# Key/value setup between the tiles of the first norm, a mix product on two engines, six buffers and six kept blocks for |W2|, one scale product for layer 1

## The diff under test

Five edits. The folding of key and value matrices is split and placed between norm tiles (TensorE after tiles 9 and 13, VectorE at pairs 6 and after 7), and VectorE's order of statistics and evacuations is shifted by one pair. Odd mix products go to VectorE, even ones stay on GpSimd. The sums over W2 use six staging buffers in place of three (the three new ones wait for the attention states), and the last six blocks are not loaded again: they are the first six that are made ternary. The attention's last steps come at blocks 0 to 2 of the FFN loop and not at 1, 3 and 5. Layer 1 keeps three blocks in the same way, and takes its three scales from one product with three columns. Five of the loads of x for the epilogue wait until the kept blocks have been used.

```diff
-        SOFF = (Y, Y + 4096, YT + 6 * 2048, XB, XB + 4096)
-        stg = [at("stage%d" % k, SOFF[k], [128, 1024], F32) for k in range(5)]
+        SOFF = (Y, Y + 4096, YT + 6 * 2048, XB, XB + 4096, YT, YT + 2 * 2048, YT + 4 * 2048)
+        stg = [at("stage%d" % k, SOFF[k], [128, 1024], F32) for k in range(8)]
...
+        KEEP = 6
+        SLOT = {}
+        for i in range(J):
+            SLOT["a2", i] = (0, 1, 2, 5, 6, 7)[i % 6]
+        for T in range(KEEP, J):
+            SLOT["t2", T] = (3, 4, 2, 0, 1)[(T - KEEP) % 5]
+        for i in range(32):
+            SLOT["a1", i] = i % 3
+        for b in range(3, 32):
+            SLOT["t1", b] = 2 if b == 3 else b % 2
...
 # loads (sync engine), the first use of a buffer
+                if pk is None:
+                    if k < 2:
+                        e.wait_ge(s_xt, 16)
+                    elif k == 2:
+                        e.wait_ge(s_ab1, 16)
+                    elif k < 5:
+                        e.wait_ge(s_f1, J)
                     else:
-                        e.wait_ge(s_f1, J)
+                        e.wait_ge(s_stb, G)
...
 # TensorE, in the loop over norm tiles t
+                if t == 9:
+                    e.wait_ge(s_kvin, 16)
...
+                    m.then_inc(s_su, 1)
+                if t == 13:
+                    e.wait_ge(s_d0, 1)
...
+                    m.then_inc(s_su, 1)
...
-                    for k in range(2, 5):
-                        scale(4, WN[k], k)
-                        e.wait_ge(s_scd, k + 1)
+                    scale(4, scl[:, 2:5], 2)
+                    e.wait_ge(s_scd, 3)
...
 # VectorE, norm
+            for q in range(8):
+                stat(2 * q)
                 if q:
-                    evac(2 * q - 2)
+                    nmr(q - 1)
+                stat(2 * q + 1)
+                if q >= 2:
+                    evac(2 * q - 4)
                 if q == 4:
                     e.tensor_copy(owb[:], owf[:])._wait_ge(s_owin, 16).then_inc(s_ow, 1)
+                if q == 6:
+                    setup_a()
+            nmr(7)
+            evac(12)
+            setup_b()
             evac(14)
...
 # VectorE, mix
+            def mix_a(n):
+                a, c = n // DC, n % DC
+                if n == 1:
+                    e.wait_ge(s_ev, 8)
+                    e.wait_ge(s_eva, 8)
+                else:
+                    e.wait_ge(s_xs, n - 1)
+                e.tensor_scalar(mixt[1][:], X[(a + 2) % G][:, c, :], gsig[:, c:c + 1], None, Alu.mult).then_inc(s_mtd, 1)
...
             for n in range(32):
                 a, c = n // DC, n % DC
+                if n % 2 == 0:
+                    mix_a(n + 1)
                 mix_b(n)
...
             for p in range(J):
                 clip1(p)
-                if p in (1, 3, 5):
-                    post(G - 1, (p - 1) // 2)
-                absw(16 + p, p, s_abs2)
+                if p < 3:
+                    post(G - 1, p)
+                absw(16 + p, ("a2", p), s_abs2)
...
 # GpSimd
-            for n in range(32):
+            for n in range(0, 32, 2):
                 mix_a(n)
...
-            for i in range(8):
+            for i in range(3):
+                xload(i)
+            e.wait_ge(s_td, KEEP)
+            for i in range(3, 8):
                 xload(i)
```

More of the change, by code:

```diff
@@ L141, in build_core @@
         WN = ("w1", "w2", "dt", "x", "f")
-        wsum = {n: scl[:, 4 * i:4 * i + 1] for i, n in enumerate(WN)}
-        wscl = {n: scl[:, 4 * i + 1:4 * i + 2] for i, n in enumerate(WN)}
-        wrec = {n: scl[:, 4 * i + 2:4 * i + 3] for i, n in enumerate(WN)}
+        wsum = {n: scl[:, i:i + 1] for i, n in enumerate(WN)}
+        wscl = {n: scl[:, 8 + i:9 + i] for i, n in enumerate(WN)}
+        wrec = {n: scl[:, 16 + i:17 + i] for i, n in enumerate(WN)}
         hcar, pcar, mcar = car[:, 0:8], car[:, 8:16], car[:, 16:24]
@@ L160, in build_core @@
         s_w1in = [sem("w1_in%d" % k) for k in range(8)]
-        s_S = [sem("stage_in%d" % k) for k in range(5)]
+        s_S = [sem("stage_in%d" % k) for k in range(8)]
         s_spill, s_xback = sem("xn_spilled"), sem("xn_back")
@@ L167, in build_core @@
         s_tp, s_ev, s_eva = sem("ln1_tr"), sem("ln1_evac_dve"), sem("ln1_evac_act")
-        s_mt, s_xs, s_sq, s_kvm = sem("mix_half"), sem("mix_made"), sem("mix_sq"), sem("kv_mm")
+        s_mtp, s_mtd, s_xs, s_sq, s_kvm = sem("mix_half_pool"), sem("mix_half_dve"), sem("mix_made"), sem("mix_sq"), sem("kv_mm")
         s_am, s_dp, s_stb = sem("attn_act"), sem("attn_dve"), sem("states_bf")
@@ L186, in build_core, with w2_block, l1_block, tern_src @@
         blk = E(nc.Block())
[L189 to L198, removed]
+        KEEP = 6
[8 more added lines that the diff above has]
+            SLOT["t1", b] = 2 if b == 3 else b % 2
+        LOADS = list(SLOT)
+        CNT = {k: 16 * len([q for q in LOADS[:n + 1] if SLOT[q] == SLOT[k]]) for n, k in enumerate(LOADS)}
+        PREV = {k: ([q for q in LOADS[:n] if SLOT[q] == SLOT[k]] or [None])[-1] for n, k in enumerate(LOADS)}
+        def w2_block(T):
+            return J - KEEP + T if T < KEEP else T - KEEP
+        def l1_block(i):
+            return i + 3 if i < 29 else i - 29
+        def tern_src(T):
+            if T < J:
+                return ("a2", J - KEEP + T) if T < KEEP else ("t2", T)
+            b = T - J
+            return ("a1", 29 + b) if b < 3 else ("t1", b)
         def l1_kind(b):
@@ L242, in _ @@
                 e.dma_start(out=w1all[:, 4096 * i:4096 * (i + 1)], in_=w1p[:, i * 4096:(i + 1) * 4096]).then_inc(s_w1in[i], 16)
[L243 to L247, removed]
+            for key in LOADS:
+                kind, i = key
+                k = SLOT[key]
+                pk, q = PREV[key] or (None, 0)
+                if pk is None:
+                    if k < 2:
+                        e.wait_ge(s_xt, 16)
+                    elif k == 2:
@@ L248, in _ @@
                         e.wait_ge(s_ab1, 16)
-                    elif k < 2:
-                        e.wait_ge(s_xt, 16)
-                    else:
-                        e.wait_ge(s_f1, J)
-                else:
[L254 to L264, removed]
@@ L265, in _ @@
-                i = r % 32
-                src = (w2p if r < 64 else l1p)[:, i * 1024:(i + 1) * 1024]
+                    elif k < 5:
+                        e.wait_ge(s_f1, J)
+                    else:
+                        e.wait_ge(s_stb, G)
+                elif pk == "a2":
+                    if q >= J - KEEP:
+                        e.wait_ge(s_td, q - (J - KEEP) + 1)
+                    else:
+                        e.wait_ge(s_abs2, q + 1)
+                elif pk == "t2":
+                    e.wait_ge(s_td, q + 1)
+                elif pk == "a1":
+                    if q >= 29:
+                        e.wait_ge(s_td, J + q - 29 + 1)
+                    elif act_abs(q):
+                        e.wait_ge(s_absa, n_abs(q, True))
+                    else:
+                        e.wait_ge(s_absd, n_abs(q, False))
+                else:
+                    e.wait_ge(s_td, J + q + 1)
@@ L267, in _ @@
+                if kind == "a2":
+                    src = w2p[:, i * 1024:(i + 1) * 1024]
+                elif kind == "t2":
+                    src = w2p[:, w2_block(i) * 1024:(w2_block(i) + 1) * 1024]
+                elif kind == "a1":
+                    src = l1p[:, l1_block(i) * 1024:(l1_block(i) + 1) * 1024]
+                else:
+                    src = l1p[:, i * 1024:(i + 1) * 1024]
                 e.dma_start(out=stg[k][:], in_=src).then_inc(s_S[k], 16)
@@ L285, in _ @@
                 m.then_inc(s_tp, 1)
[L286 to L297, removed]
+                if t == 9:
+                    e.wait_ge(s_kvin, 16)
+                    for h in range(2):
+                        for c in range(DC):
+                            m = e.matmul(ps[0:N, 128 + h:129 + h], kvs[:, h * 512 + c * N:h * 512 + (c + 1) * N], lnb[:, c:c + 1],
+                                         start=(c == 0), stop=(c == DC - 1))
+                    m.then_inc(s_su, 1)
+                if t == 13:
+                    e.wait_ge(s_d0, 1)
+                    for h in range(2):
+                        for c in range(DC):
+                            m = e.matmul(ps[:, h * N:(h + 1) * N], onesf[:], kvs[:, h * 512 + c * N:h * 512 + (c + 1) * N],
+                                         start=(c == 0), stop=(c == DC - 1))
+                    m.then_inc(s_su, 1)
             for a in range(G):
@@ L315, in _, with scale @@
                     e.matmul(bank(kb + 3)[0:N, :], oned[:], sqx[n % 2][:], start=st, stop=sp)._wait_ge(s_sq, n + 1).then_inc(s_kvm, 1)
-            def scale(b, n, k):
-                e.matmul(ps[:, 512 * b:512 * b + 1], onesf[:], wsum[n], start=True, stop=True)._wait_ge(s_sum, k + 1).then_inc(s_scm, 1)
-            scale(3, "w1", 0)
+            def scale(b, cols, k):
```

(110 more changed lines are left out.)

2 lines of the change are left out of this document (removed).

## What the kernel has to compute

```python
xn = _layernorm(x)                                             # first norm
# layer 0, attention (N = 64 states, 1024 features)
x_cat   = concatenate([xn[:, shift:], xn[:, :-shift]])         # shift: half of the sequence
x_shift = x_cat * g + xn * (1 - g)                             # the mix; g: sigmoid of the gates
x_norm  = layernorm(x_shift) * ln_w + ln_b
k, v    = x_norm @ key_w.T, x_norm @ value_w.T
wkv     = exp(-exp(time_first) * k) * v
states  = scan(states * exp(time_decay) + wkv);  s = states @ output_w.T
# layer 0, FFN with ternary weights, W1 [4096, 1024], W2 [1024, 4096]
T(w)    = clip(round(w / max(mean(abs(w)), 1e-8)), -1, 1)
ffn     = gelu(xn @ T(W1).T + b1) @ T(W2).T + b2
x       = x + s * silu(ffn)
# layer 1: norm, then three ternary products (W_dt, W_x, weight), each with its own scale
# from mean(abs(w)); a scan over the tokens; x = x + s * silu(...)
```

## Where the time went without the edit

| | |
|---|---|
| time, median of 3 runs | 1097.65 us (1096.82 to 1098.31) |
| the profiled execution | 1094.83 us |
| its span, slowest core | 1093.3 us |
| PE (TensorE) busy | 822.3 us, 75% |
| DVE (VectorE) busy | 694.6 us, 64% |
| ACT (ScalarE) busy | 653.4 us, 60% |
| POOL (GpSimd) busy | 117.7 us, 11% |
| chain that ended last | PE 33%, issue 24%, DVE 16%, ACT 13%, DMA 9% |
| W2 blocks, from issue to landing | 5.9 us, median of 64 |

### Profiler output for the unedited kernel

How to read it: one execution, slowest core, us unless ns; L and a number is a source line. 1 busy time by engine, 2 the same in 40 slices (tenths; PEclk the granted TensorE clock), 3 DMA queues, 4 the chain that set the end, 5 groups by cost and what they waited for, 6 DMA issues and landing times.

```text
span 1093.3 us, 11858 instructions; the slowest of 8 cores (1080.3 to 1093.3 us)
## 1 busy us (share of the span) xinstructions
PE 822.3 (75%) x3907; PEld 384.4 (35%) x3978; DVE 694.6 (64%) x1160; ACT 653.4 (60%) x831; POOL 117.7 (11%) x134
## 2 busy tenths in 40 slices
PE   2356567789778678778799999999999998358660
PEld 1242222334334333323345444434544443233220
DVE  5647677734556446767753268885326888629994
ACT  5748896767558555565458545545854554455661
POOL 0029710000200000100110001111000111000000
PEclk9999999999889888889999999999999999559985
DMA  8991168698567544444330002223000222100211
GB/s 251 344 345 59 43 164 292 215 309 286 158 217 220 172 147 95 135 145 126 81 112 1 1 10 49 48 58 68 1 1 10 49 49 58 38 1 10 27 22 19
DMA packets 32907, 121.32 MB, mean 111 GB/s; under 512 B 4496, under 2 KB 4752, under 8 KB 31568
## 3 DMA queue, kind: packets, MB, share of 16 engines
q1 hardware_dynamic: 22832, 93.30, 26.7%
q0 software_dynamic: 10016, 27.27, 12.1%
HBM read 102.73 MB, written 17.83 MB: 110 GB/s over the span
## 4 chain that ended last, share of the span: by engine, by line
PE 33%; issue 24%; DVE 16%; ACT 13%; DMA 9%; SPq 2%; POOL 2%; DVEq 0%; ACTq 0%; POOLq 0%
PE ps L366 13%; PE ps L330 10%; PE ps L427 5%; DMA stage<-w2p 5%; DMA stage<-l1p 3%; DMA w1f<-w1p 2%; ACT hq L839 2%; DVE l_c L622 2%; ACT L860 2%; DVE l1q L587 2%; SPq L235 1%; DVE l_c L657 1%; DVE absc L591 1%; PE ps L340 1%; ACT x1n L899 1%
## 5 line engine op out<-in xcount | busy, mean ns | idle before, releaser
L366 PE MATMUL ps<-xslot,l1q 128*128 128x512 bf16 x1006 | 246.8, 405 | 45.3 <-ACT l_gt L968 23.1
L330 PE MATMUL ps<-xslot,w1q 128*128 128x512 bf16 x994 | 240.9, 392 | 26.5 <-DVE w1q L581 19.3
L340 PE MATMUL ps<-hq,w2q 128*128 128x512 bf16 x750 | 168.2, 379 | 0.8
L366 PEld LDWEIGHTS ps<-xslot,l1q 128*128 128x128 fp8e4 x1024 | 103.2, 103 | 183.8 <-issue 82.3
L330 PEld LDWEIGHTS ps<-xslot,w1q 128*128 128x128 fp8e4 x1024 | 98.7, 100 | 146.8 <-issue 51.1
L839 ACT ACTIVATE hq<-ps,vp 128x512 bf16<-128x512 f32 x128 | 87.5, 693 | 80.1 <-PE ps L330 79.8
L340 PEld LDWEIGHTS ps<-hq,w2q 128*128 128x128 fp8e4 x768 | 75.1, 98 | 90.7
L1002 POOL DMA_DIRECT2D outT<-l_c x32 | 28.2, 881 | 637.3 <-DVE l_c L661 637.3
L591 DVE TENSOR_REDUCE absc<-stage 128x1 f32<-128x1024 f32 x56 | 67.7, 1213 | 42.0 <-DMA stage<-l1p 27.5
L959 ACT ACTIVATE l_al<-l_al 128x512 f32<-128x512 f32 x32 | 20.2, 630 | 122.5 <-DVE l_al L629 122.5
L833 ACT ACTIVATE stage<-stage,scl 128x1024 int32<-128x1024 f32 x64 | 72.0, 1142 | 29.5 <-DMA stage<-w2p 17.7
(11 more groups left out here) (163 smaller groups left out, 1277.6 us busy)
## 6 DMA issues: line engine op xcount, KB each, us to landing
stage<-w2p SPq DMA_DIRECT2D x64, 512.0 KB, 5.9
stage<-l1p SPq DMA_DIRECT2D x64, 512.0 KB, 4.6
w1f<-w1p SPq DMA_DIRECT2D x8, 2048.0 KB, 39.9
outT<-l_c POOLq DMA_DIRECT2D x33, 256.0 KB, 4.8
xtile<-x SPq DMA_DIRECT2D x16, 512.0 KB, 15.8
xring<-xT POOLq DMA_DIRECT2D x27, 256.0 KB, 4.3
outT<-xring POOLq DMA_DIRECT2D x27, 256.0 KB, 3.1
xnspill<-xslot POOLq DMA_DIRECT2D x1, 1024.0 KB, 5.5
```

The source lines that it names most:

```text
L330: m = e.matmul(bank(b), w1q[p][:, c * 128:(c + 1) * 128], X[g][:, c, :], start=(c == 0), stop=(c == DC - 1))
L340: m = e.matmul(bank(b), w2q[j][:, c * 128:(c + 1) * 128], hq[j][:], start=(j == 0), stop=(j == J - 1))
L366: m = e.matmul(bank(w), l1q[4 * c + w][:, d * 128:(d + 1) * 128], src[:, d, :], start=(d == 0), stop=(d == DC - 1))
```

## Measured

Faster: a run takes 2.5% less time than it did.

The changed kernel took 1070.14 us (median of 4 runs) against 1097.24 us for the kernel before: the ratio is 0.9747, with a 95% interval of 0.9715 to 0.9779. That is 24 to 31 us faster (1097.24 times one minus the ends of the interval). Forecast were 1065 us, 1050 to 1080. One of the four runs of the changed kernel was in a slower state of the chip (1087.89 us, two cores at a lower granted clock), and the ratio leaves it out.

The account below looks back on a forecast made before the run. No single engine sets the pace where the change acts; a chain passing from engine to engine does. Savings of 11 + 2 + 10 + 5 + 4 = 32 us lead to 1065 us, range 1050 to 1080.

Parts of the forecast that it names:

- Setup moved between norm tiles: Between first norm and first mix step: all but GpSimd's first product of the 13.30 us moves between norm tiles; 11 us off.
- Mix product on two engines: Mix stage: sixteen products of 0.5 us move to DVE, which at some 50 us replaces POOL as limit; 2 us off.
- Six buffers for the sums over W2: Layer 0's first FFN product: DVE's 14.3 us of waits for W2 blocks mostly go; 10 us off.
- some microseconds: Early in layer 0's first FFN product: cost of blocks 3 to 5 not loading before the attention states are done.
- Six kept blocks of W2: End of layer 0's first FFN product: kept blocks cover the chain's 7.09 us wait for the first reloaded block; 5 us.
- Layer 1, one scale product and three kept blocks: Layer 1's start: one scale product saves 2 us, kept blocks about 2 more; the fourth block still comes in; 4 us.
- the gain would last to the end: After the changed stages: they follow each other on the chain and PE's own pace comes after, so the gain should last.
- The sum of 32 us: Whole kernel: 11 setup, 2 mix, 10 six buffers, 5 kept blocks and 4 layer 1 give 32 us off.
- The strongest way to a slower kernel: DVE stretches the mix by 15 us and deeper |W2| loads run no faster: about 1101 us; slower given 0.03.

## Afterwards

### Why the prediction was right, and which terms were off

The forecast was 1065 us, within 1050 to 1080, and the changed kernel took 1070.14 us. The main cause of the measured 27 us is that two waits left the chain between engines. One is the setup of the key and value matrices: it stood alone between the norm and the mix, a gap of 13.29 us that is now 2.06 us on every core. With the setup alone put back behind the norm the kernel took 1083.54 us, which is 0.9841 of the time before, where the whole change gave 0.9747; that is 10.3 us. The other is the supply of W2 blocks: with three buffers and three kept blocks in place of six the kernel took 1082.52 us, ratio 0.9839, which is 10.1 us. Most of the rest is layer 1's start (4.4 us) and the mix (1.55 us), both read from the traces alone. The mechanism was right in the setup and in the six buffers. The terms were not all of the right size, and the stages below are given as the median of the eight cores of a profiled run, with the slowest core beside it.

- **Setup moved between norm tiles: forecast 11 us, measured 11.23 us in the gap on every core and about 10.3 us of the time.** The step holds. TensorE and VectorE had room in the norm, where ScalarE was busy nearly all the time in its last third, and the norm did not get longer (63.7 us before, 63.8 after). The row of the kernel before, from 44 us to the end of the norm, with busy times of TensorE, its weight loads, VectorE, ScalarE and GpSimd, then clock, DMA share and GB/s:

```profile
44.00:65.20 21.20, 7.55 (x64) 6.58 (x64) 7.19 (x19) 20.02 (x23) 0.00 (x0) 1.00 1.01 348
```

- **Mix product on two engines: forecast 2 us, measured 1.55 us (0.45 on the slowest core).** The size was about right and the reason was not. The prediction said that VectorE would take GpSimd's place as the limit with some 50 us of work. It did not get there: its work stayed at 42.0 us, since sixteen products of 0.54 us came in (8.0 us in fifteen of them) while the 32 sums fell from 30.3 to 23.4 us. No engine's sum of work sets the length of this stage (ScalarE's 46.7 us are the most, of 56.5). Shortening ten of ScalarE's sums over W1, which leaves the scale of W1 wrong, took 3.3 us off it, a second buffer for GpSimd's products 0.3 us, both together 6.6 us. Then it took 49.2 us, of which VectorE worked 42.9 and waited 5.1 before its sums. That the slowest core shows only 0.45 us is chance: its granted clock fell to 0.50 in the last 3.4 us of the stage, as on three others of the eight cores.
- **Six buffers for the sums over W2: forecast 10 us, measured 8.1 us (6.45 on the slowest core).** The mechanism holds and the price of the start was too low. The prediction called the wait of three of the six buffers for the attention states "some microseconds"; VectorE waited 10.2 us for blocks 3, 5 and 6 on the slowest core. All loads that had been held back were issued when the states were done, together with three loads of x, and block 6 landed 16 us later. With those buffers released one attention group earlier the waits were 1.5 us, the stage 67.80 us instead of 75.24, and the kernel took 1064.53 us, ratio 0.9673. That also shows that six buffers did what they were reckoned to do: after the start a block took 1.73 us, which is VectorE's own sum and clip back to back.
- **Six kept blocks of W2: forecast 5 us, measured 0.9 us (3.2 on the slowest core).** This is the largest mis-sized term. The prediction took the 7.09 us that the chain gives to the DMA for a wait for the first reloaded block. It was the second one, and the time runs from the issue of the load, beside the scale and the work on the first block; TensorE itself stood for 2.97 us. That wait stood on three of the eight cores only, with at most 0.8 us on the others, and the slowest core was one of the three. No run changed the kept blocks alone.
- **Layer 1, one scale product and three kept blocks: forecast 4 us, measured 4.4 us** between the last sum and the first matmul of layer 1, on the slowest core as in the median. This is read from the two traces; no run isolated it. 1.66 us instead of 4.2 us pass from the last sum to the first rounding, and the fourth block still has to come in, as forecast: ScalarE stood 2.76 us for it, where it stood 3.27 us for the third before.
- **That the gain would last to the end** held for groups 2 and 3 (543.8 us before and 543.5 after in the medians), but not quite for layer 1 of group 0: it took 157.2 us before and 159.2 after. The granted TensorE clock in that stretch was 0.923 before and 0.907 after, while TensorE's waits for other engines were as long as before. On the slowest core it does not show (160.94 and 160.34 us), since before this core already had a clock of 0.902 there.

The sum of 32 us was thus about 5 us above the 27 us that the runs show, and over by the kept blocks and the start of the six buffers, both of them waits for DMA. Part of the good fit is luck: on the slowest core of the kernel before, the norm was 1.5 us longer than the median, the second W2 block came late and layer 1 ran at a low clock, and its span fell by 26.8 us where the median core's fell by 22.2. The strongest way to a slower kernel, a mix stage stretched by 15 us, did not come about. Its 1101 us was also added up wrongly: it sets 15 us against the 11 of the setup alone, and with the forecast 4 us of layer 1 and 5 us of kept blocks it comes to about 1093 us, below the 1097.65 us of the kernel before.

### What to carry to other kernels

A stretch in which a few small pieces follow each other over several engines, with next to nothing beside them, is a safe thing to remove: here 11.23 of 13.29 us came off, because the pieces fitted into slack before it, and the window of that stretch gave the number. More buffers help only from the moment when their memory is free, so ask of each new buffer which event releases it, and price the start of the stage apart from its steady pace. For a load on the chain take the idle time of the engine that consumes it, not the time from issue to landing, and see whether it stands on all cores. Where a stage changed by a few microseconds only, compare the medians of the cores: one core can differ from the next by as much.

### What the runs showed of the hardware that was not expected

VectorE's mix sum (two SBUF inputs, 128x512) got faster without a change of its own when GpSimd made half as many products, and GpSimd's product got slower. The groups of the mix stage, first in the kernel before, then in the changed one:

```profile
L983 POOL TENSOR_SCALAR mixt<-xslot,sm 128x512 f32<-128x512 bf16 x30 | 49.0, 1647 | 14.3 <-DVE xs L532 14.0
L532 DVE SCALAR_TENSOR_TENSOR xs<-xslot,sm,mixt 128x512 bf16<-128x512 bf16 x32 | 30.3, 955 | 11.0 <-POOL mixt L983 7.9 <-PE ps L315 3.0
```

```profile
L1039 POOL TENSOR_SCALAR mixt<-xslot,sm 128x512 f32<-128x512 bf16 x15 | 27.7, 1847 | 23.5 <-DVE xs L584 23.5
L584 DVE SCALAR_TENSOR_TENSOR xs<-xslot,sm,mixt 128x512 bf16<-128x512 bf16 x32 | 23.4, 746 | 9.5 <-PE ps L347 4.8 <-POOL mixt L1039 4.5
```

The Trainium skill, page "GPSIMD Engine Reference", specifications, says that GpSimd's SBUF interfaces are shared with VectorE and that the two contend where a VectorE instruction has two SBUF inputs; these means (955 to 746 ns, and 1647 to 1847 ns) agree with it. They hold on all eight cores (935 to 961 ns and then 746 to 753, 1647 to 1682 ns and then 1845 to 1879); no run tried which instruction of VectorE slows the product.

TensorE's granted clock differs between cores of one run, and two single cores can mislead. Windows of the start of the first FFN product, first in the changed kernel, then with the buffers released earlier (columns of the earlier trace rows):

```profile
121.90:153.00 31.10, 18.98 (x56) 6.50 (x56) 17.05 (x23) 20.16 (x23) 1.65 (x3) 0.78 0.53 150
```

```profile
122.90:153.00 30.10, 21.73 (x90) 8.86 (x91) 24.02 (x30) 26.97 (x31) 2.40 (x3) 0.94 0.83 248
```

The mean clock is 0.78 where PE stood idle for blocks, and 0.94 where it did so less, which looks like a price of the waits. But over the eight cores the first 31 us of the stage went at 0.72 to 0.94 in the changed kernel and at 0.83 to 0.94 with the early release. In the kernel before, the slowest core went at 1.00 with TensorE busy for 18.86 of 31 us, as little as here. So these runs don't show that the waits lowered the clock. What a lower clock goes with is seen in layer 1 of group 0 of the kernel before: at 0.923 and 0.924 this stage took 156.8 to 157.3 us on five cores, at 0.902 it took 160.9 us on one.
